# Window row numbers read ahead on SyncE, and the residual of layer 1 loaded tile by tile on ScalarE's queue

## The chip, the cores and the metric

One core of one Trainium2 chip. The metric is the device time of one execution in microseconds; the kernel before took 2402.67 us (median of 3, 2400.47 to 2408.41).

## The reference, cut to what matters

Two graph layers over 6,250 nodes and 106,250 edges sorted by destination. Each normalises the node rows, projects them, gathers a projected row per edge, weighs it with a per-edge product and sums by destination.

```python
h = jnp.maximum(_layernorm(x, axis=-1), 0.0)
x = x + _L0_gnn_ref(h, node_vec1, src, dst, edge_attr_4, edge_attr_12, ...)
h = jnp.maximum(_layernorm(x, axis=-1), 0.0)
x = x + _L1_gnn_ref(h, src, dst, edge_attr_64, edge_attr_4, ...)
# inside each layer
e0, e1 = h0[edge_src], h1[edge_src]        # gather
w = edge_net(edge_features) or edge_query @ tp_weight
agg = jax.ops.segment_sum(products(w, e0, e1, edge_attr), edge_dst, N)
out = skip(x) + linear(agg)                # layer 0: both scaled by node_vec1
```

## The kernel before

A first phase normalises and projects all nodes (50 tiles of 128) and writes the gather table, the residual rows `xs` and zeroed sums to DRAM. The main phase runs layer 0 and then layer 1 in passes of four blocks of 384 edges: GpSimd issues three indirect gathers a block (12 a pass), TensorE computes the edge weights, VectorE multiplies them with the gathered rows into `Pr`, TensorE aggregates with a selection matrix, and a 128-row output product leaves in `sums`. SyncE stores `sums` as four 32-row windows at row numbers that it reads from `base_sb`; windows alternate between two accumulators, and a store waits for the one two blocks ahead of it to land. Three passes later SyncE loads a tile of 91 rows of both accumulators into `accin`, VectorE adds it to the residual `X1`, and in layer 0 the tile is normalised and projected for layer 1. In layer 0 the first matmul of the main phase waits for a chain: SyncE loads `rad_f`, ScalarE and VectorE split it into three bfloat16 parts, SyncE stores and reloads them. VectorE runs in program order, so a wait for `accin` holds the next multiply too.

Of the kernel before, what the change touches and what calls it, by code (L numbers as in the profile page):

```python
# [18 lines left out]
F = S0 + 3 * V1  # L19
# [3 lines left out]
WIN = 32  # L23
CHUNKS = 3
SUP = CHUNKS * P
QUAD = 4
# [93 lines left out]
def gnn_kernel(nc, x, z_t, src_t, dst_t, dst_flat, base_row, y_t, rad_t, rad_q, query_t,  # L120
# [3 lines left out]
    with ctx:  # L124
# [21 lines left out]
        z_sb = sb("z_sb", [P, NT])  # L146
        ident = sb("ident", [P, P])
# [68 lines left out]
        zf_out = sem("zf_out")  # L216

# [13 lines left out]
        def load_node_weights(eng, n, w_in):  # L231

            a0, b0, a1, b1, _, _ = node_and_output_weights(n)
            eng.dma_start(ra[n][:, 0:S0], a0).then_inc(w_in, 16)
            eng.dma_start(ra[n][:, S0:2 * S0], b0).then_inc(w_in, 16)
            for c in range(3):
                rows = slice(c, 3 * (V1 - 1) + c + 1, 3)
                eng.dma_start(rb[n][rows, c * V1:(c + 1) * V1], a1).then_inc(w_in, 16)
                skip = slice((3 + c) * V1, (4 + c) * V1) if n == 0 else slice(3 * V1 + c, 6 * V1, 3)
                eng.dma_start(rb[n][rows, skip], b1).then_inc(w_in, 16)  # L240
# [51 lines left out]
        def first_phase():  # L292
            setup_ctx = ExitStack()
            with setup_ctx:
# [37 lines left out]
                def sync_setup(sp):  # L332
                    sp.wait_ge(zeroed, 1)
                    load_node_weights(sp, 0, w_in[0])

                def sync_next(sp):

                    sp.dma_start(fc1_sb[:, :], w_fc1).then_inc(f_in, 16)
                    sp.dma_start(fc2_sb[:, :], w_fc2).then_inc(f_in, 16)
                    sp.dma_start(tp_sb[:, :], tp_w).then_inc(f_in, 16)  # L340
                    load_output_weights(sp, 0, u_in[0])
                    sp.wait_ge(zeroed, 7)
                    load_node_weights(sp, 1, w_in[1])
                    load_output_weights(sp, 1, u_in[1])
# [117 lines left out]
                def vector_end(dve):  # L462
                    dve.wait_ge(chk_t, 1)
                    dve.tensor_reduce(out=worst1[:, :], in_=tps[0:1, 0:FG], op=ALU.max, axis=AX.X).then_inc(chk, 1)
                    dve.wait_ge(chk, 2)
                    dve.tensor_scalar(flag[:, :], worst1[:, :], 0.0, None, ALU.is_le)
# [4 lines left out]
                               "sync": sync_setup, "sync_next": sync_next, "sync_end": sync_end, "gpsimd_end": gpsimd_end})  # L471


        def node_phase(X, beside):
# [39 lines left out]
            with nc.Block() as block:  # L514
                @block.sync
                def _(sp):
                    def load_x(first, last, done):
                        sp.dma_start(X[:, first * BATCH * F:last * BATCH * F].rearrange("p (t f) -> p t f", f=F),
                                     x[first * BATCH * P:last * BATCH * P, :].rearrange("(t p) f -> p t f", p=P)).then_inc(done, 16)

                    load_x(0, 1, loaded[0])
                    beside["sync"](sp)
                    load_x(1, 2, loaded[1])
                    sp.dma_start(z_sb[:, :], z_t).then_inc(z_in, 16)
                    load_x(2, 4, x_more)
                    load_x(4, NBATCH, x_loaded)
                    beside["sync_next"](sp)
                    sp.dma_start(z_flat.rearrange("(t p) -> p t", p=P), z_t).then_inc(zf_out, 16)

                    def batches(i):  # L530
                        for b in range(2):
                            q = 2 * i + b
                            rows = bass.ds(q * BATCH * P, BATCH * P)
                            sp.wait_ge(row_done, (q + 1) * BATCH)
                            sp.dma_start(table[n][rows, :].rearrange("(t p) f -> p t f", p=P), rows2[:, b, :, :]).then_inc(rows_out[b], 16)
                            sp.dma_start(xs[rows, :].rearrange("(t p) f -> p t f", p=P), x_batch(q)).then_inc(xs_out, 16)
                    rolled(sp, NBATCH // 2, batches, tail=2)
                    for b in range(2):
                        sp.wait_ge(rows_out[b], 8 * NBATCH)
                    sp.wait_ge(xs_out, 16 * NBATCH)  # L540
                    sp.wait_ge(zf_out, 16)
                    beside["sync_end"](sp)
# [130 lines left out]
                def _(act):  # L673
# [23 lines left out]

                    std(0)
# [23 lines left out]
        def main_phase():  # L722
# [26 lines left out]
            x1_in, z1_in, sums_zero1 = sem("x1_in"), sem("z1_in"), sem("sums_zero1")  # L749
# [85 lines left out]
            with main_ctx:  # L835
# [4 lines left out]
                z1 = tmp("z1", [TR, NTILE])  # L840
# [12 lines left out]
                with nc.Block() as block:  # L853

                    @block.sync
                    def _(sp):
                        def layer(L):
# [15 lines left out]
                            def store_sums(i, j):  # L873

                                before = 2 * (j // 2) + j % 2 - 2 if j >= 2 else j + 2
                                start = sp.value_load(base_sb[0:1, bass.ds(QUAD * i + j, 1)], min_val=0, max_val=NPAD - WIN)
                                to = acc[n][j % 2, bass.ds(start, WIN), :]
                                waits_alone(sp, e.sum_done, i + 1, 1)
                                waits_alone(sp, e.sum_out[before], 16 * (i + 1) if j >= 2 else 16 * i, 16)
                                sp.dma_start(to, sums[j * WIN:(j + 1) * WIN, :]).then_inc(e.sum_out[j], 16)  # L880
# [43 lines left out]
                            def quad(i):  # L924
# [7 lines left out]
                                if within(i - 1, 0, NQUAD):  # L932
                                    for j in range(QUAD):
                                        store_sums(i - 1, j)
# [12 lines left out]
                            def drain():  # L947
                                last = NTILE - 1
                                windows_stored(last - 2)
                                load_sums(last - 2)  # L950
                                for j in range(QUAD):
                                    store_sums(NQUAD - 2, j)
# [3 lines left out]
                                for j in range(LAST):  # L956
                                    store_sums(NQUAD - 1, j)
# [31 lines left out]

                        with sp.If(is_windowed(sp)):  # L990
                            layers[0][0]()
                            layers[0][1]()
                            layers[1][0]()
                            layers[0][2]()
                            sp.wait_ge(sums_zero1, ZERO1)
                            layers[1][1]()
                            layers[1][2]()
                        with sp.Else():
                            layers[0][3]()
                            sp.wait_ge(edges[0].tile_out, 16 * NTILE)  # L1000
                            layers[1][3]()
# [6 lines left out]
                    def _(pool):  # L1008
                        def layer(L):
                            n, e = L.n, edges[L.n]  # L1010

                            def gather(i, j):
                                g = QUAD * i + j

                                waits_alone(pool, e.idx_done, g + 1, 1)
# [9 lines left out]
                            def windowed():  # L1025
                                rolled(pool, NQUAD, quad)
# [182 lines left out]
                    def _(act):  # L1209
                        def layer(L):  # L1210
# [46 lines left out]

                            def zero_next(t):
# [3 lines left out]
                            def node_norm(t):  # L1262
                                act.wait_ge(n_shift, t + 1)
                                wait_for(act, n_hT_ps, t)
# [15 lines left out]
                            def quad(i):  # L1280
                                for j in range(QUAD):
# [7 lines left out]
                                    if n == 0 and j == 3 and within(i - LAG - 1, 0, NTILE):  # L1289
                                        zero_next(i - LAG - 1)  # L1290
# [9 lines left out]
                            def windowed():  # L1300
# [7 lines left out]
                                last, t = NSUP - 1, NTILE - 1  # L1308
                                transposed(NQUAD - 2, QUAD - 1)
# [11 lines left out]
                                if n == 0:  # L1321
                                    for u in range(t - 3, t + 1):
                                        zero_next(u)
# [32 lines left out]
                            def tile(t):  # L1356
                                zero_next(t)
# [12 lines left out]
                        act.dma_start(z1[:, :], z_flat[0:TAIL0].rearrange("(t p) -> p t", p=TR)).then_inc(z1_in, 16)  # L1370
                        act.dma_start(X1[:, :].rearrange("p (t f) -> p t f", f=F), xs[0:TAIL0, :].rearrange("(t p) f -> p t f", p=TR)).then_inc(x1_in, 16)
                        for h in range(2):
                            rest = (ROWS - TAIL0) // 3
                            act.dma_start(acc[1][h, TAIL0:ROWS, :].rearrange("(p k) f -> p k f", k=3),  # L1374
                                          zero[0:rest, :].unsqueeze(1).broadcast_to([rest, 3, F])).then_inc(sums_zero1, 16)
# [9 lines left out]
                    def _(dve):  # L1385
                        def layer(L):
# [39 lines left out]
                            def add_half(t, h):  # L1426
# [6 lines left out]
                                if n == 0:  # L1433
                                    last = dve.scalar_tensor_tensor(out=x_t, in0=accin[:, slot(t), h, :], scalar=z1[:, bass.ds(t, 1)], in1=x_t, op0=ALU.mult, op1=ALU.add)
# [167 lines left out]
                        dve.wait_ge(z1_in, 16)  # L1602
                        with dve.If(is_windowed(dve)):
                            layers[0][0]()
                            layers[0][1]()
                            dve.wait_ge(x1_in, 16)
# [4 lines left out]
                        with dve.Else():  # L1611
                            dve.wait_ge(x1_in, 16)
# [50 lines left out]
```

## Time and profile before

| | before |
|---|---|
| time, median of 3 | 2402.67 us (2400.47 to 2408.41) |
| the profiled execution: its time, span | 2391.7 us, 2390.1 us |
| busy PE, DVE, ACT, POOL | 2080.9, 1522.1, 1263.0, 1659.0 us |
| mean DMA rate | 114 GB/s |
| chain that ended last | PE 80%, issue 10% |

The span is that of the one profiled execution, and its slices and rows add up to it, not to the median. "Issue" is time for which the profile names no wait. Busy time of POOL holds the gathers' descriptors; register work and waits between them stand as idle.

### The profile page before, as it was taken

Reading aid. Unit: us, or ns where it says so; the run is one execution under the profiler, and the core shown is the slowest. Engines: PE = TensorE matmul, PEld = TensorE weight load, DVE = VectorE, ACT = ScalarE, POOL = GpSimd, SP = SyncE. Lnnn points to the kernel's source line nnn. Section 1 sums busy time; section 2 is a strip of 40 time slices with the busy share of each in tenths; the row PEclk is TensorE's granted clock in tenths of the full one; section 3 lists DMA queues with packets and bytes.
Section 4 is the critical chain, followed back from the end, with each engine's and each line's share of the span. In section 5 each row is a group of like instructions: output and inputs, shape, how many; then the busy total and the mean of one; then the engine's idle time right before and its main releaser. Section 6 shows DMA issues by size and latency. Waiting matters only on the chain.

```text
span 2390.1 us, 76057 instructions
## 1 busy us (share of the span) xinstructions
PE 2080.9 (87%) x20252; PEld 1492.0 (62%) x20252; DVE 1522.1 (64%) x5133; ACT 1263.0 (53%) x6585; POOL 1659.0 (69%) x1719
## 2 busy tenths in 40 slices
PE   6956888888888888888886999999999999999997
PEld 5745666666666666666664666666666666666665
DVE  4324776677777777777674666666666666666664
ACT  3414455555555555555552555555555555555554
POOL 3124777777777777777772777777777777777773
PEclk9988999999999999999996999999999999999998
DMA  7463444444444444444442344444444444444442
GB/s 175 160 155 87 116 121 124 113 121 124 123 124 124 124 120 121 122 121 121 117 120 60 97 109 104 106 103 106 108 108 107 108 107 105 104 104 106 108 106 71
DMA packets 268830, 272.26 MB, mean 114 GB/s; under 512 B 88529, under 2 KB 230986, under 8 KB 268656
## 3 DMA queue, kind: packets, MB, share of 16 engines
q0 software_dynamic: 82976, 147.77, 25.4%
q1 hardware_dynamic: 159268, 111.55, 16.5%
q10 hardware_dynamic: 26539, 12.40, 2.0%
q8 instruction: 20, 0.33, 0.1%
q14 instruction: 27, 0.21, 0.0%
HBM read 219.47 MB, written 52.05 MB: 114 GB/s over the span
## 4 chain that ended last, share of the span: by engine, by line
PE 80%; issue 10%; ACTq 1%; DMA 1%; ACT 0%; DVE 0%; SPq 0%; POOL 0%; POOLq 0%; DVEq 0%
PE aps L804 28%; PE wps L784 15%; PE wps L782 11%; PE tps L824 8%; PE tps L1094 6%; PE hps L777 3%; PE tps L825 2%; PE tps L1096 2%; PE aps L1120 1%; PE tps L1098 1%; ACTq L1374 1%; PE aps L1119 1%; DMA split_d<-rad_p 0%; PE aps L1110 0%; DMA accin<-acc 0%
## 5 line engine op out<-in xcount | busy, mean ns | idle before, releaser
L1017 POOL DMA_INDIRECT G<-table,idx x1662 | 1622.0, 976 | 594.2 <-issue 457.0
L804 PE MATMUL aps<-Pr,S 128*32 128x160 f32 (+1 forms) x13296 | 712.3, 337 | 133.1 <-issue 125.5
L804 PEld LDWEIGHTS aps<-Pr,S 128*32 128x32 f32 x13296 | 445.5, 110 | 319.1 <-issue 256.7
L791 DVE TENSOR_TENSOR Pr<-wps,G 128x288 f32<-128x288 f32 x1385 | 550.1, 446 | 0.0
L793 DVE TENSOR_TENSOR Pr<-wps,G 128x384 f32<-128x384 f32 x554 | 306.2, 553 | 374.0 <-PE wps L784 237.4
L784 PE MATMUL wps<-tp_sb,query 64*128 64x224 f32 x1662 | 391.3, 369 | 0.0
L1233 ACT ACTIVATE agg_sb<-aps 128x64 f32<-128x64 f32 x554 | 121.9, 220 | 430.9 <-PE aps L804 427.1
L1401 DVE TENSOR_TENSOR S<-eq,meta_sb 128x384 f32<-128x384 f32 x554 | 307.4, 555 | 41.9 <-PE aps L804 31.8
L784 PEld LDWEIGHTS wps<-tp_sb,query 64*128 64x128 f32 x1662 | 291.5, 188 | 62.4 <-issue 46.2
L809 ACT ACTIVATE agg_sb<-aps 32x32 f32<-32x32 f32 x1662 | 312.9, 188 | 19.4
L782 PE MATMUL wps<-fc_sb,hid 100*128 100x192 f32 x1662 | 319.6, 328 | 0.0
L782 PEld LDWEIGHTS wps<-fc_sb,hid 100*128 100x128 f32 x1662 | 281.0, 192 | 0.2
L1094 PE MATMUL tps<-ident,agg_sb 128*96 128x128 f32 (+1 forms) x554 | 175.1, 316 | 92.4 <-issue 86.7
L1094 PEld LDWEIGHTS tps<-ident,agg_sb 128*96 128x96 f32 (+1 forms) x554 | 72.9, 132 | 261.6 <-issue 200.5
L1249 ACT ACTIVATE T<-tps 32x32 f32<-32x32 f32 x1108 | 201.1, 182 | 9.6
L824 PE MATMUL tps<-r,T 96*128 96x160 f32 (+1 forms) x1120 | 198.9, 323 | 2.9 <-ACT T L1249 2.0
L1244 ACT ACTIVATE T<-tps 96x128 f32<-96x128 f32 (+1 forms) x554 | 152.2, 275 | 88.7 <-PE tps L1096 40.1
L824 PEld LDWEIGHTS tps<-r,T 96*128 96x128 f32 (+1 forms) x1120 | 164.4, 198 | 51.0 <-issue 47.1
L814 ACT ACTIVATE agg_sb<-aps 32x64 f32<-32x64 f32 x831 | 166.0, 200 | 0.0
L1393 DVE TENSOR_TENSOR eq<-win,meta_sb 128x96 f32<-128x96 f32 x554 | 138.4, 250 | 5.3
L1436 DVE TENSOR_TENSOR X<-accin,X 91x160 f32 (+1 forms) x138 | 44.3, 321 | 148.9 <-DMA accin<-acc 148.8
L1216 ACT ACTIVATE hid<-hps 100x384 f32<-100x384 f32 x277 | 133.3, 481 | 5.1 <-PE hps L777 4.9
(138 smaller groups left out, 1790.8 us busy)
## 6 DMA issues: line engine op xcount, KB each, us to landing
query<-query_t SPq DMA_DIRECT2D x139, 192.0 KB
G<-table,idx POOLq DMA_INDIRECT x1662
rad<-split_d SPq DMA_DIRECT2D x417, 54.0 KB
accin<-acc SPq DMA_DIRECT2D x138, 113.8 KB
acc<-sums SPq DMA_DIRECT2D x554, 20.0 KB
acc<-zero POOLq DMA_DIRECT2D x20, 400.0 KB, 3.6
acc<-zero ACTq DMA_DIRECT2D x69, 113.8 KB
split_d<-rad_p SPq DMA_DIRECT2D x70, 108.0 KB
```

The source lines that it names most:

```text
L782: return nc.tensor.matmul(out_ap, hid[:, j % 2, c * P:(c + 1) * P], fc2_sb[:, :], start=True, stop=True)
L784: return nc.tensor.matmul(out_ap, query[:, j // 2, e0:e0 + P], tp_sb[:, :], start=True, stop=True)
L791: return dve.tensor_tensor(out_p[:, :, col:col + 3 * V1].rearrange("p c (d v) -> p c d v", d=3), w[:, :, w_col:w_col + V1].unsqueeze(2).br ...
L793: dve.tensor_tensor(out_p[:, :, 0:2 * F].rearrange("p c (h f) -> p c h f", h=2)[:, :, :, 0:S0], w[:, :, 0:2 * S0].rearrange("p c (h f) -> ...
L804: return nc.tensor.matmul(out_ap, s_ap, p_ap[:, cols], start=start, stop=stop, tile_position=tile)
L809: last = act.activation(dst[rows, S0:S0 + V1], src[rows, S0 + c * V1:S0 + (c + 1) * V1], ACT.Copy)
L814: last = act.activation(dst[rows, S0 + V1:F].rearrange("p (m v) -> p m v", m=2), pair, ACT.Copy)
L824: nc.tensor.matmul(sums_ps(), T1[0:L.k1, k, :, :].rearrange("p q w -> p (q w)"), r1[n][0:L.k1, k, :], start=(k == 0), stop=False)
L1017: pool.indirect_dma_start(out=G[:, j, c, :], out_offset=None, in_=table[n][:, :], in_offset=bass.IndirectOffsetOnAxis(ap=idx[:, j, c:c + 1 ...
L1094: nc.tensor.transpose(tps[0:L.k1, 0:P], agg_sb[:, b, 0:L.k1], ident[:, :])
L1249: last = act.activation(T2[k * V1:(k + 1) * V1, j, :], tps[0:V1, P + k * WIN:P + (k + 1) * WIN], ACT.Copy)
L1401: dve.tensor_tensor(S[:, j % 2, :, :, :], eq[:, j % 2, :, :].unsqueeze(2).broadcast_to(shape), meta_sb[:, bass.ds(g * CHUNKS, CHUNKS), 1:5 ...
```

## The change

- The reads of a pass's four row numbers stand together ahead of the wait for `sums` (each stood ahead of its own store).
- The single load of `X1` (3.9 MB) at the opening of the main phase becomes one load a tile, issued on ScalarE's queue two passes ahead of its use; VectorE waits for it tile by tile.
- `z1` (the node scale in tiles of 91) is loaded by SyncE in the first phase, after the first two batches.
- The first four index copies move to the end of the first phase on VectorE.
- `zero_next(t)`, which clears a tile of layer 1's sums, runs four passes earlier; the fill of the rows behind the last tile is dropped (it stays on the general path).
- Half of the first weight loads move from SyncE's queue to ScalarE's.

```diff
+        def load_scalar_weights(eng, n, w_in):      # a0, b0: 2 loads
+        def load_vector_weights(eng, n, w_in):      # a1, b1: 6 loads
...
                 def sync_setup(sp):
-                    sp.wait_ge(zeroed, 1)
-                    load_node_weights(sp, 0, w_in[0])
+                    load_scalar_weights(sp, 0, w_in[0])
+
+                def scalar_setup(act):
+                    act.wait_ge(zeroed, 1)
+                    load_vector_weights(act, 0, w_in[0])
...
                     dve.wait_ge(chk, 2)
+                    dve.wait_ge(big_in, 80)
+                    for j in range(QUAD):
+                        dve.tensor_copy(idx[:, j, :], src_sb[:, j * CHUNKS:(j + 1) * CHUNKS]).then_inc(first_idx, 1)
...
-                    rolled(sp, NBATCH // 2, batches, tail=2)
+                    batches(0)
+                    sp.wait_ge(zf_out, 16)
+                    sp.dma_start(z1[:, :], z_flat[0:NTILE * TR].rearrange("(t p) -> p t", p=TR)).then_inc(z1_in, 16)
+                    with sp.Fori(1, NBATCH // 2) as i:
+                        batches(i)
...
-                            def store_sums(i, j):
+                            def first_row(i, j):
+                                return sp.value_load(base_sb[0:1, bass.ds(QUAD * i + j, 1)], min_val=0, max_val=NPAD - WIN)
+
+                            def store_sums(i, j, start):
 
                                 before = 2 * (j // 2) + j % 2 - 2 if j >= 2 else j + 2
-                                start = sp.value_load(base_sb[0:1, bass.ds(QUAD * i + j, 1)], min_val=0, max_val=NPAD - WIN)
...
                                 if within(i - 1, 0, NQUAD):
+                                    starts = [first_row(i - 1, j) for j in range(QUAD)]
                                     for j in range(QUAD):
-                                        store_sums(i - 1, j)
+                                        store_sums(i - 1, j, starts[j])
...
-                            sp.wait_ge(sums_zero1, ZERO1)
+                            sp.wait_ge(sums_zero1, 16 * NTILE)
...
-                                waits_alone(pool, e.idx_done, g + 1, 1)
+                                if n == 0 and isinstance(g, int) and g < QUAD:
+                                    pool.wait_ge(first_idx, g + 1)
+                                else:
+                                    waits_alone(pool, e.idx_done, g + 1 - (QUAD if n == 0 else 0), 1)
...
+                            def load_x1(t):
+
+                                wait_for(act, x1_in, 16 * t)
+                                act.dma_start(x1_tile(t), xs[tile_rows(t), :]).then_inc(x1_in, 16)
...
+                                    if n == 0 and j == 0 and within(i + 2 - LAG, 0, NTILE):
+                                        load_x1(i + 2 - LAG)
-                                    if n == 0 and j == 3 and within(i - LAG - 1, 0, NTILE):
-                                        zero_next(i - LAG - 1)
+                                    if n == 0 and j == 3:
+                                        zero_next(i)
...
                                 if n == 0:
-                                    for u in range(t - 3, t + 1):
-                                        zero_next(u)
                                     node_norm(t - 1)
...
-                        act.dma_start(z1[:, :], z_flat[0:TAIL0].rearrange("(t p) -> p t", p=TR)).then_inc(z1_in, 16)
-                        act.dma_start(X1[:, :].rearrange("p (t f) -> p t f", f=F), xs[0:TAIL0, :].rearrange("(t p) f -> p t f", p=TR)).then_inc(x1_in, 16)
-                        for h in range(2):
-                            rest = (ROWS - TAIL0) // 3
-                            act.dma_start(acc[1][h, TAIL0:ROWS, :].rearrange("(p k) f -> p k f", k=3),
-                                          zero[0:rest, :].unsqueeze(1).broadcast_to([rest, 3, F])).then_inc(sums_zero1, 16)
...
                                 if n == 0:
+                                    if h == 0:
+                                        dve.wait_ge(x1_in, 16 * (t + 1))
...
-                        dve.wait_ge(z1_in, 16)
                         with dve.If(is_windowed(dve)):
-                            layers[0][0]()
                             layers[0][1]()
-                            dve.wait_ge(x1_in, 16)
```

## Rows read from the trace of the kernel before

**Rows 1.** The chain that ended last, 135 to 225 us: start us, us, what.

```profile
153.33 4.02 ACTq L1371
...
173.91 10.26 ACTq L1374
...
185.53 0.37 ACT rad_p L1221
...
196.94 0.57 PE hps L777
```

**Rows 2.** GpSimd's groups in 220 to 1240 us (layer 0), then 1320 to 2350 us (layer 1).

```profile
line engine op names shapes xcount | busy us, mean ns | idle before us <-releasers
L1017 POOL DMA_INDIRECT G<-table,idx x794 | 773.1, 974 | 247.5 <-issue 218.5 <-DVE idx L1413 29.0
...
L1017 POOL DMA_INDIRECT G<-table,idx x804 | 786.1, 978 | 244.9 <-issue 220.8 <-DVE idx L1413 24.1
```

**Rows 3.** TensorE's waits in the same two windows: total us, times, longest.

```profile
PE aps L804 <- issue: 86.3, 65, 2.9
...
PE aps L804 <- issue: 39.2, 66, 1.5
```

More of the change, by code:

```diff
@@ L146, in gnn_kernel @@
         z_sb = sb("z_sb", [P, NT])
+        z1 = sb("z1", [TR, NTILE])
         ident = sb("ident", [P, P])
@@ L216, in gnn_kernel @@
         zf_out = sem("zf_out")
+        z1_in = sem("z1_in")
+        first_idx = sem("first_idx")
         def keep_clock(count):
@@ L229, in gnn_kernel @@
         NODE_LOADS, OUTPUT_LOADS = 8, 7
-        def load_node_weights(eng, n, w_in):
-            a0, b0, a1, b1, _, _ = node_and_output_weights(n)
+        def load_scalar_weights(eng, n, w_in):
+            a0, b0 = node_and_output_weights(n)[0:2]
             eng.dma_start(ra[n][:, 0:S0], a0).then_inc(w_in, 16)
             eng.dma_start(ra[n][:, S0:2 * S0], b0).then_inc(w_in, 16)
+        def load_vector_weights(eng, n, w_in):
+            a1, b1 = node_and_output_weights(n)[2:4]
             for c in range(3):
@@ L342, in sync_next @@
                     sp.wait_ge(zeroed, 7)
-                    load_node_weights(sp, 1, w_in[1])
+                    load_scalar_weights(sp, 1, w_in[1])
+                    load_vector_weights(sp, 1, w_in[1])
                     load_output_weights(sp, 1, u_in[1])
@@ L470, in first_phase @@
                                "vector_early": radial_weight_parts, "vector_late": vector_late,
-                               "sync": sync_setup, "sync_next": sync_next, "sync_end": sync_end, "gpsimd_end": gpsimd_end})
+                               "scalar": scalar_setup, "sync": sync_setup, "sync_next": sync_next, "sync_end": sync_end, "gpsimd_end": gpsimd_end})
         def node_phase(X, beside):
@@ L540, in _ @@
                     sp.wait_ge(xs_out, 16 * NBATCH)
-                    sp.wait_ge(zf_out, 16)
+                    sp.wait_ge(z1_in, 16)
                     beside["sync_end"](sp)
@@ L696, in table_row @@
                         act.activation(rows2[:, b, r, :], o, ACT.Copy, scale=z_sb[:, bass.ds(t, 1)]).then_inc(row_done, 1)
+                    beside["scalar"](act)
                     std(0)
@@ L748, in main_phase @@
             split_mid, split_lo, split_out = sem("split_mid"), sem("split_lo"), sem("split_out")
-            x1_in, z1_in, sums_zero1 = sem("x1_in"), sem("z1_in"), sem("sums_zero1")
+            x1_in, sums_zero1 = sem("x1_in"), sem("sums_zero1")
             n_stats, n_moments, n_newton, n_shift = sem("n_stats"), sem("n_moments"), sem("n_newton"), sem("n_shift")
@@ L839, in main_phase @@
                 X1 = tmp("X1", [TR, NTILE * F])
-                z1 = tmp("z1", [TR, NTILE])
                 accin = tmp("accin", [TR, 2, 2, F])
@@ L950, in drain @@
                                 load_sums(last - 2)
+                                starts = [first_row(NQUAD - 2, j) for j in range(QUAD)] + [first_row(NQUAD - 1, j) for j in range(LAST)]
                                 for j in range(QUAD):
-                                    store_sums(NQUAD - 2, j)
+                                    store_sums(NQUAD - 2, j, starts[j])
                                 store_tile(last - 3)
@@ L956, in drain @@
                                 for j in range(LAST):
-                                    store_sums(NQUAD - 1, j)
+                                    store_sums(NQUAD - 1, j, starts[QUAD + j])
                                 windows_stored(last)
@@ L988, in _, with zero_rest @@
                         layers = [layer(L0), layer(L1)]
+                        def zero_rest():
+                            for h in range(2):
+                                rest = (ROWS - TAIL0) // 3
+                                sp.dma_start(acc[1][h, TAIL0:ROWS, :].rearrange("(p k) f -> p k f", k=3),
+                                             zero[0:rest, :].unsqueeze(1).broadcast_to([rest, 3, F])).then_inc(sums_zero1, 16)
                         with sp.If(is_windowed(sp)):
@@ L998, in _ @@
                         with sp.Else():
+                            zero_rest()
                             layers[0][3]()
@@ L1025, in windowed @@
                             def windowed():
-                                rolled(pool, NQUAD, quad)
+                                rolled(pool, NQUAD, quad, head=2)
                             def chunk(m):
@@ L1262, in node_norm @@
                             def node_norm(t):
-                                act.wait_ge(n_shift, t + 1)
-                                wait_for(act, n_hT_ps, t)
+                                waits_alone(act, n_shift, t + 1, 1, (n_hT_ps, t))
                                 act.activation(n_hn[:, :], x1_tile(t), ACT.Relu, scale=n_y[:, 3:4], bias=n_sh[:, 0:1]).then_inc(n_norm, 1)
@@ L1308, in windowed @@
                                 last, t = NSUP - 1, NTILE - 1
+                                if n == 0:
+                                    load_x1(t)
                                 transposed(NQUAD - 2, QUAD - 1)
@@ L1356, in tile @@
                             def tile(t):
+                                load_x1(t)
                                 zero_next(t)
@@ L1611, in _ @@
                         with dve.Else():
-                            dve.wait_ge(x1_in, 16)
                             layers[0][4]()
```

## The prediction

> Two stretches matter: the hand-over from the node phase to the edge phase, and the 69 or so passes of each layer.
>
> At the hand-over ScalarE's queue issues the residual's load and then sits in two zero fills; it is only free at 184.17 us [rows 1]. Its first cast waits behind them, begins at 185.53, and the first matmul follows at 196.94, 11.4 us later [rows 1]. The change takes all of this off that queue, so the cast can start once its own load has landed, which I estimate at 156 to 157 us (2.5 us after the phase opens at 153.33). With the same 11.4 us behind it, the first matmul comes at about 168: 28 us earlier.
>
> In the passes SyncE's stores come closer together, so the sums for the residual should arrive about 1 us sooner, and VectorE stalls less. TensorE stood idle before the aggregation for 86.3 us in layer 0 and 39.2 us in layer 1 [rows 3], which tempts to a gain of 90 us. I do not believe it: GpSimd's gathers fill their windows. In layer 0, 773.1 busy plus 247.5 between them is 1020.6 of 1020 us; in layer 1, 786.1 plus 244.9 is 1031.0 of 1030 [rows 2], and nearly every gap is 0.3 us of issue, which nothing in the change shortens. The passes can only use up the lead of the gathers: about 7 us in layer 0 and 4 us in layer 1.
>
> Off the drain of layer 0 come four zero fills and some row reads, about 4 us; the opening loads may give 1. Sum: 28 + 7 + 4 + 4 + 1 = 44 us off 2402.67, so 2359.
>
> The time would end slower if 69 more issues on ScalarE's queue, about 0.4 us each, delayed the packed sums in every pass while the hand-over's loads still queued behind gathers: 2415. The other miss is larger gain: were gathers paced by their consumers, the 90 us would come as well, 2275 (a chance of 1 in 10).
>
> Likeliest 2359 us, range 2338 to 2374; faster by over 0.3%: 0.95, within: 0.03, slower: 0.02.

## The result, and the profile after

The changed kernel takes 2326.84 us (median of 4, 2322.22 to 2332.34) against 2403.91 (median of 4, 2400.47 to 2408.41): a ratio of 0.9679, 95% interval 0.9652 to 0.9706, 77 us less. The forecast was 2359 us in 2338 to 2374: the direction was right, the gain was 1.75 times what was forecast, and the time lies below the range. Of the fourteen runs of the kernel before that were taken beside the experiments, on two chips, five were in a slower state (2437.71 to 2461.49 us, granted clock 0.940 to 0.949) and are left out of the ratios below. The two profiled executions differ by 69.9 us of span (2390.1 and 2320.2); the accounts below are of these two.

| | before | after |
|---|---|---|
| span of the profiled execution (its time) | 2390.1 (2391.7) | 2320.2 (2322.22) us |
| TensorE's mean granted clock | 0.971 | 0.985 |
| first matmul of layer 0's edges | 196.94 | 166.28 us |
| 13th gather starts (the first that waits for a buffer) | 202.8 | 174.0 us |
| from there to the last gather of layer 0 | 1051.6 | 1039.6 us |
| last gather of layer 0 to first gather of layer 1 | 40.6 | 34.8 us |
| first to last gather of layer 1 | 1064.7 | 1045.6 us |
| last gather to the end | 30.5 | 26.2 us |

The lower five rows add up to the span: 28.8 us come from the hand-over, 12.0 from layer 0's passes, 5.8 from the turn between the layers, 19.0 from layer 1's passes and 4.3 from the end, 69.9 in all (differences of the unrounded times).

Chain that ended last, changed kernel, 153 to 167 us (start us, us, what). It answers to [rows 1]:

```profile
159.77 0.37 ACT rad_p L1253
...
161.33 2.08 DMA split_d<-rad_p
...
164.17 2.06 DMA rad<-split_d
...
166.28 0.38 PE hps L796
```

No fill or residual load of ScalarE's queue stands in it, and the two trips to DRAM behind the cast take 2.08 and 2.06 us where they took 5.47 and 3.55.

GpSimd's groups in two windows of the changed kernel, layer 0 (220 to 1180 us) and layer 1 (1270 to 2280 us); it answers to [rows 2]:

```profile
L1049 POOL DMA_INDIRECT G<-table,idx x756 | 730.5, 966 | 230.3 <-issue 217.2 <-DVE idx L1446 13.1
...
L1049 POOL DMA_INDIRECT G<-table,idx x802 | 766.3, 955 | 244.3 <-issue 220.2 <-DVE idx L1446 24.1
```

GpSimd still fills its windows: in layer 0, 730.5 + 230.3 is 960.8 of 960 us, and in layer 1, 766.3 + 244.3 is 1010.6 of 1010. But a gather now takes 966 and 955 ns on the mean, 974 and 978 before. The gap is the same 0.3 us.

TensorE's waits in layer 0 (200 to 1180 us), then layer 1 (1270 to 2280 us), total, times, longest; they answer to [rows 3]:

```profile
PE aps L823 <- issue: 50.5, 66, 2.7
PE aps L823 <- DVE Pr L810: 39.8, 59, 0.9
...
PE aps L823 <- DVE Pr L810: 17.8, 41, 1.5
PE aps L823 <- issue: 3.2, 6, 0.8
```

In layer 0 the stall ahead of the aggregation did not shrink in total, 50.5 + 39.8 us where it was 86.3, but it now comes in 125 pieces of 0.7 us and not in 65 of 1.3. In layer 1 it fell from 39.2 to 21.0 us.

VectorE's waits ahead of its multiply (`Pr`) and its residual sum (`X`) tell what replaced what. Before, layer 0 (220 to 1240 us) and then layer 1 (1320 to 2350 us):

```profile
DVE Pr L793 <- PE wps L782: 95.9, 127, 3.4
...
DVE X L1434 <- DMA accin<-acc: 47.8, 61, 1.2
...
DVE Pr L793 <- issue: 7.5, 4, 3.8
DVE Pr L793 <- DMA G<-table,idx: 1.3, 3, 0.8
...
DVE Pr L793 <- PE wps L784: 232.2, 131, 3.5
DVE X L1436 <- DMA accin<-acc: 128.9, 64, 2.7
```

After (200 to 1180 us, and 1270 to 2280 us):

```profile
DVE Pr L812 <- issue: 162.1, 183, 3.8
DVE Pr L812 <- DMA G<-table,idx: 71.4, 62, 1.3
...
DVE X L1469 <- DMA accin<-acc: 1.5, 3, 1.0
...
DVE Pr L812 <- PE wps L803: 109.6, 69, 2.8
DVE Pr L812 <- issue: 101.7, 74, 3.0
DVE Pr L812 <- DMA G<-table,idx: 76.8, 42, 3.5
...
DVE X L1471 <- DMA accin<-acc: 23.0, 20, 2.0
```

The wait for the accumulator tile is nearly gone in layer 0 (1.5 us) and down from 128.9 to 23.0 in layer 1. The multiply waits less for the edge weights and more for gathered rows; a larger part of its waits, 162.1 and 101.7 us, has no cause that the profile names. SyncE's queue in one pass of layer 0, before and then after (start us, us; "x4" is from the first store's start to the last's end):

```profile
716.69 4.29 SPq L880 DMA_DIRECT2D acc<-sums  x4
721.28 0.34 SPq L885 DMA_DIRECT2D rad_f<-rad_q  x1
...
723.82 0.35 SPq L897 DMA_DIRECT2D accin<-acc  x1
```

```profile
721.48 2.74 SPq L900 DMA_DIRECT2D acc<-sums  x4
724.47 0.34 SPq L905 DMA_DIRECT2D rad_f<-rad_q  x1
...
726.94 0.35 SPq L917 DMA_DIRECT2D accin<-acc  x1
```

The mean of layer 0's passes is 4.31 us for the four stores before and 2.78 after. From the first store to the accumulator load it is 7.1 us before and 5.5 after: 1.7 us earlier (1.1 us in the mean of layer 1's passes, 6.6 and 5.5). A part stays between the stores: in 300 to 1100 us of the changed kernel SyncE waits 22.3 us, 0.4 us a pass, for an earlier store of `sums` to land.

### The profile page after: what moved, and what is told of

The parts are those of the page before. It is cut to its first block, busy times and chain, and to the rows that moved or that the text cites. A ratio compares the mean times of both kernels' runs of the same rounds, so it can differ in the third digit from the quotient of the medians.

```text
span 2320.2 us, 76258 instructions
## 1 busy us (share of the span) xinstructions
PE 2065.8 (89%) x20252; PEld 1482.3 (64%) x20252; DVE 1518.6 (65%) x5133; ACT 1258.0 (54%) x6585; POOL 1633.8 (70%) x1719
## 4 chain that ended last, share of the span: by engine, by line
POOL 32%; issue 25%; PE 23%; DMA 7%; DVE 5%; ACT 1%; POOLq 0%; DVEq 0%; SPq 0%; ACTq 0%
POOL G L1049 32%; PE aps L823 9%; PE wps L803 7%; DMA G<-table,idx 6%; DVE Pr L810 3%; PE tps L843 3%; PE tps L1126 2%; PE wps L801 1%; PE tps L844 1%; PE tps L1130 1%; DVE Pr L812 1%; DVE idx L1446 0%; DMA accin<-acc 0%; POOLq L114 0%; DVE n_st L1476 0%
## 5 line engine op out<-in xcount | busy, mean ns | idle before, releaser
L1049 POOL DMA_INDIRECT G<-table,idx x1662 | 1596.8, 961 | 549.2 <-issue 476.3
L823 PE MATMUL aps<-Pr,S 128*32 128x160 f32 (+1 forms) x13296 | 704.0, 334 | 123.7 <-DVE Pr L810 64.9
L843 PE MATMUL tps<-r,T 96*128 96x160 f32 (+1 forms) x1120 | 193.0, 316 | 2.9 <-ACT T L1281 2.0
L843 PEld LDWEIGHTS tps<-r,T 96*128 96x128 f32 (+1 forms) x1120 | 158.6, 192 | 48.8 <-issue 45.1
L1266 ACT ACTIVATE agg_sb<-aps 32x96 f32<-32x96 f32 x554 | 125.0, 226 | 0.0
```

The source lines that it names most:

```text
L823: return nc.tensor.matmul(out_ap, s_ap, p_ap[:, cols], start=start, stop=stop, tile_position=tile)
L843: nc.tensor.matmul(sums_ps(), T1[0:L.k1, k, :, :].rearrange("p q w -> p (q w)"), r1[n][0:L.k1, k, :], start=(k == 0), stop=False)
L1049: pool.indirect_dma_start(out=G[:, j, c, :], out_offset=None, in_=table[n][:, :], in_offset=bass.IndirectOffsetOnAxis(ap=idx[:, j, c:c + 1 ...
```

## Why gathers differ in length

A gather takes 0.94 to 0.95 us, or up to 1.6. In VectorE's and GpSimd's timelines of the kernel before most of the long ones sit at one place:

```profile
723.21 0.16 DVE L1413 COPY idx<-src_sb 128x3 int32 x1
...
723.27 0.55 DVE L1401 TENSOR_TENSOR S<-eq,meta_sb 128x384 f32<-128x384 f32 x1
723.32 1.32 POOL L1017 DMA_INDIRECT G<-table,idx  x1 [0.30 <-issue]
```

Here a gather starts 0.05 us into the product `S` (0.55 us) and takes 1.32 us. Counted from the 13th gather of each layer 0 and the first of each layer 1 (starts from 0.05 us ahead of that of an `S` to 0.45 us behind it count as inside it; over 1.0 us is long):

| | starts inside S: long / not | starts elsewhere: long / not |
|---|---|---|
| before, layer 0 | 76 / 16 | 27 / 700 |
| before, layer 1 | 55 / 11 | 32 / 733 |
| after, layer 0 | 56 / 8 | 21 / 734 |
| after, layer 1 | 23 / 10 | 29 / 769 |

What VectorE does at the start of a gather sorts the others too. Of the gathers from 200 us on in both kernels that start with at least 0.15 us of a VectorE instruction ahead of them, or with VectorE idle:

| VectorE at the gather's start | long | not |
|---|---|---|
| in `S` (two inputs in SBUF) | 203 | 20 |
| in another product or sum with two inputs in SBUF (`eq`, `X`, `rad_r`, `rad_p`) | 84 | 115 |
| in the multiply `Pr` (`wps` lies in PSUM) | 0 | 922 |
| idle | 0 | 1120 |

The 816 gathers that the table leaves out start in the last 0.15 us of an instruction or in another kind of one; 31 of them are long.

The Trainium skill's page "SBUF — State Buffer", section "SBUF: two separate sides", says that VectorE and GpSimd share a port pair that the one which starts first holds for its whole instruction, and that a VectorE instruction with two SBUF inputs takes it against a GpSimd instruction that reads SBUF. The tables agree with the second part: `S` reads `eq` and `meta_sb`, both in SBUF, and 210 of the 255 gathers that start inside it are long, while none of the 922 that start in `Pr` is. Who starts first does not decide it in the old kernel with two gathers a block, further down: there gathers that start 0.15 us ahead of `S` are long and `S` is not.

## The experiments

**The row reads alone.** The kernel before, with only the four row reads of a pass moved ahead of the wait for the sums.

```diff
 # before.py
+  starts = [first_row(i - 1, j) for j in range(QUAD)]
   for j in range(QUAD):
-      store_sums(i - 1, j)          # reads its row, waits, stores
+      store_sums(i - 1, j, starts[j])
```

> The kernel before, with the row reads alone moved ahead of the wait for the sums. Theory: the reads alone give what the passes gained (gathers of layer 0 from first resumed to last 12 us shorter, of layer 1 19 us shorter) and about 3 us at the turn and the end, so 2404 - 34 = 2370 us, with the first matmul still at about 197 us and the mean gather of layer 1 near 957 ns instead of 979. Rival: the gathers got shorter through the other parts (the residual in tiles, the earlier zero fills); then this kernel stays at 2398 to 2404 us, with a mean gather of 979 ns.

Measured: 2352.96 us (2347.19 to 2354.57), 51 us below the kernel before in the result above, which was not measured beside it, and 0.9715 of the runs of before on its own chip (interval 0.9618 to 0.9811, wide because those ran from 2397 to 2430 us). The theory's direction, 17 us more than it asked for by the medians; the profiled spans differ by 37.2 us (2390.1 and 2352.9), near the 34 of the theory. First matmul at 197.05, gathers of layer 0 over 1041.5 us, turn 35.6, gathers of layer 1 over 1047.0 with a mean of 0.957 us, end 25.8. So the reads alone are enough for most of what the passes gained (10.1 of 12.0 and 17.6 of 19.0 us), 5.0 of the turn's 5.8 and all of the end's 4.3. The rival is out.

**The row reads put back.** The changed kernel, each read again ahead of its own store.

> The changed kernel, with each row read put back ahead of its own store. Theory: only the hand-over's gain and the shorter turn between the layers are left, 2327 + 32 = 2359 us; first matmul at about 166 us, mean gather of layer 1 back at about 979 ns, the four stores of a pass about 4.3 us apart again instead of 2.8. Rival (other parts shortened the passes): 2327 to 2333 us, mean gather 957 ns.

Measured: 2357.49 us (2355.76 to 2358.02), as expected to 2 us, 31 above the changed kernel (34.9 by the profiled spans). First matmul at 165.78; the four stores of a pass take 4.3 us again; layer 1's gathers over 1072.6 us at a mean of 0.988 us, its passes 15.54 us long, turn 39.4, end 29.7. Layer 0's gathers took 1040.5 us, however, about as long as after (1039.6), against the theory: in layer 0 the rest of the change shortens them by 11.1 us without the reads, as the reads do by 10.1 us without the rest, and what part of the rest does it was not isolated. VectorE's wait for the accumulator tile is back in both layers (240 to 1150 us, and 1360 to 2200 us):

```profile
DVE X L1465 <- DMA accin<-acc: 47.1, 58, 1.1
...
DVE X L1467 <- DMA accin<-acc: 116.4, 54, 2.4
```

**S reduced to one column.** The kernel before; in the rolled passes the product `S` is replaced by a copy of one column, so its values there are stale.

```diff
-  dve.tensor_tensor(S[:, j % 2, :, :, :], eq..., meta_sb..., ALU.mult).then_inc(e.S_done, 1)
+  dve.tensor_copy(S[:, j % 2, 0, 0, 0:1], eq[:, j % 2, 0, 0:1]).then_inc(e.S_done, 1)   # in the loop
```

> The kernel before, with the selection product S (128x384, 0.55 us on VectorE) replaced in the rolled passes by a copy of one column, so S is stale there and the sums are not the reference's. Theory: a gather is stretched when it starts inside S, so with S gone nearly no gather of the rolled passes is over 1.0 us (191 of 1662 were) and their mean falls from 977 to about 948 ns. If the gathers also set the pace, the time falls by their 50 us of excess to about 2355 us. Rival (the gathers are stretched by DMA traffic of other queues): still about 190 long gathers, mean about 975 ns, and a time that falls only by what a lighter VectorE gives.

Measured, in one run: 75 gathers over 1.0 us where there were 191, and their time over 0.945 us summed 15.3 us where it was 53.7; the mean was 956 ns in layer 0 and 952 in layer 1. GpSimd's group in 1320 to 2350 us, to be read beside the 978 ns of [rows 2]:

```profile
L1017 POOL DMA_INDIRECT G<-table,idx x769 | 732.0, 952 | 299.0 <-issue 188.5 <-DVE idx L1416 70.2 <-DMA table<-n_rows 40.4
```

So `S` stretches most of the long gathers, against the rival; "nearly none" was too much: of the 75 left, 72 start inside a VectorE instruction with two inputs in SBUF, 33 of them the sum of the accumulator tile into `X`. With `S` small, GpSimd's slack also shows as waits: in layer 1, 55 of 819 gathers start more than 0.35 us after the one before has ended, 25.4 us in all beyond the usual 0.3 us gap; in the kernel before none of 819 did. The time went the other way, to 2484.6 us: TensorE's granted clock fell in layer 0 (columns: stretch, us, busy us of PE, PEld, DVE, ACT, POOL with counts, granted clock, DMA share, GB/s):

```profile
405.04:424.44 19.40, 16.93 (x123) 11.94 (x125) 8.18 (x35) 7.58 (x34) 11.32 (x13) 0.65 0.39 98
507.12:524.44 17.32, 14.89 (x150) 11.08 (x149) 9.57 (x40) 8.52 (x40) 12.24 (x14) 0.90 0.45 112
650.00:1100.00 450.00, 398.80 (x3873) 294.00 (x3865) 249.62 (x1048) 222.46 (x1023) 301.50 (x317) 0.87 0.43 110
```

Of 62 passes of layer 0, 29 took over 16.5 us. So its time says nothing on the pace of the gathers; why the clock fell more often with a lighter VectorE stayed open.

**Two gathers a block instead of three**, in the kernel before and in the changed one; the last third of `G` stays as the first pass left it.

```diff
-  for c in range(CHUNKS):
+  for c in range(CHUNKS if isinstance(i, int) and i == 0 else CHUNKS - 1):
       pool.indirect_dma_start(out=G[:, j, c, :], ...)
...
-  dve.wait_ge(e.gathered[j], 16 * CHUNKS * (i + 1))
+  dve.wait_ge(e.gathered[j], 16 * (2 * (i + 1) + 1))
```

In the kernel before:

> The kernel before with two gathers a block instead of three (the third third of G stays as the first pass left it, so the sums are not the reference's): 8 gathers a pass need 10 us of GpSimd, so gathers can't set the pace. Theory now: before the change the passes were paced by the late accumulator load that holds VectorE and so TensorE; GpSimd's slack did not show as waits, because a gather that starts right behind an index copy starts inside the product S and is stretched. So the passes stay at about 15.4 to 15.5 us and the time at 2390 to 2430 us, as before. Rival, the prediction's theory (gathers were the floor before too): the passes of both layers fall to TensorE's own work and the time falls by at least 40 us, to 2360 or less.

Measured: 2375.43 us (2372.83 to 2376.93), between the theory's 2390 and the rival's 2360. That is 28 us below the 2403.91 of above, which was not measured beside it, and 0.9781 (0.9679 to 0.9883) of the runs on its own chip, a gain of 28 to 78 us, so the time alone does not part the two. The passes do: layer 1's did not shrink at all, 15.59 us against 15.39; layer 0's fell from 15.54 to 15.21 us, and 0.18 of these 0.33 us are the six slow passes of the kernel before that are told of below, of which this run has none.

In the changed kernel:

> The changed kernel with two gathers a block instead of three (part of G stays as the first pass left it, so the sums are not the reference's). Theory now: after the change gathers do set the pace, at 12 x 1.25 = 15.0 us a pass, and without that floor TensorE's own work does: about 14.1 us a pass in layer 0 and 14.85 in layer 1, so 2327 - 62 - 15 = 2250 us. Rival (gathers set the pace in neither kernel, TensorE's chain does): 2315 to 2330 us. The difference of the two kernels of this call would be about 150 us by the theory and stay at about 77 by the rival.

Measured: 2223.41 us (2216.29 to 2229.59), 103 us below the changed kernel and 27 below the 2250 of the theory (the ratio to the kernel before is 0.915, 0.9049 to 0.9251); passes of 14.08 us in layer 0 and 14.85 in layer 1, as it had them. The kernel before and the changed one, each with two gathers a block, differ by 152 us, as the theory had it. Leaving gathers out also takes away their transfers; that this is not what shortened the passes is argued from the kernel before, where the same cut left layer 1's as they were. GpSimd's groups, the kernel before with two gathers (1320 to 2270 us), then the changed one (1320 to 2170 us):

```profile
L1017 POOL DMA_INDIRECT G<-table,idx x489 | 506.8, 1036 | 446.6 <-DVE idx L1413 348.3 <-issue 98.3
```

```profile
L1049 POOL DMA_INDIRECT G<-table,idx x457 | 448.9, 982 | 402.4 <-DVE idx L1446 309.8 <-issue 92.6
```

Now GpSimd does wait for index copies, and even so its mean gather is longer (1036 ns). The gathers that waited are not the long ones: they start 0.3 us behind the end of `S` and take 0.95 us. The long ones, one a pass, follow another gather with the usual gap and start 0.15 us ahead of `S`, whose 0.55 us stay as they were. From VectorE's and GpSimd's timelines of the kernel before with two gathers:

```profile
1700.93 1.17 DVE L791 TENSOR_TENSOR Pr<-wps,G 128x288 f32<-128x288 f32 x3
...
1701.94 1.68 POOL L1017 DMA_INDIRECT G<-table,idx  x1 [0.30 <-issue]
...
1702.09 0.55 DVE L1401 TENSOR_TENSOR S<-eq,meta_sb 128x384 f32<-128x384 f32 x1
```

Mean pass, from the starts of SyncE's accumulator loads (62 passes of layer 0; 1400 to 2150 us in layer 1):

| | layer 0 | layer 1 |
|---|---|---|
| before | 15.54 us | 15.39 us |
| changed | 15.20 | 15.09 |
| row reads alone | 15.22 | 15.10 |
| row reads put back | 15.32 | 15.54 |
| before, two gathers | 15.21 | 15.59 |
| changed, two gathers | 14.08 | 14.85 |

## Why the prediction was right in direction and too small

**Main cause of what was measured.** Two things. First, the single load of the 3.9 MB residual and two zero fills no longer stand on ScalarE's queue ahead of the first cast, which gives 28.8 of the 69.9 us between the two profiled executions, at the hand-over; the trace shows the cast behind them before and free of them after, and with the row reads put back the first matmul of the edges still came at 165.78 us, not 196.94. Second, the row reads: read ahead of all four stores of a pass, they leave SyncE's stores 1.5 us closer together (2.74 us for the four, not 4.29), so the accumulator tile comes sooner and VectorE waits 23.0 us for it in layer 1, not 128.9. That alone, put into the old kernel, took it from 2403.91 to 2352.96 us (not measured side by side; it is 0.9715 of the old kernel's runs on its own chip, 0.9618 to 0.9811), and put back out of the new one cost 31 us (2357.49). By the profiled executions the reads alone give 37.2 of the other 41.1 us, in the passes, the turn between the layers and the end. For layer 1, the turn and the end the two runs agree. Layer 0's 12.0 us are less clear: without the reads the rest of the change still gives 11.1 of them, and what in it does so is open.

**The hand-over: 28 us forecast, 28.8 measured** (30.7 at the first matmul). The forecast took the cast's start as soon as its own load lands plus an unchanged 11.4 us chain. In fact the first phase ended 4.9 us later than before (the flag is written at 152.40 us, not 147.50; a wait of ScalarE for the table's store grew from 6.2 to 15.2 us), but the chain behind the cast shrank to 6.5 us, 4.1 of them its two trips through DRAM, which had taken 9.0 with the residual's load and the fills issued ahead of them. The two misses nearly cancel: that 28 came so close is luck.

**The opening loads: 1 us forecast.** The first matmul of all came 2.7 us earlier (12.57, not 15.28), and the first phase still ended 4.9 us later. That is a loss, and it stands inside the hand-over's sum.

**The passes: 7 and 4 us forecast, 12.0 and 19.0 measured. This is the step that failed:** "GpSimd's gathers fill their windows", so "the passes can only use up the lead" that gathers had over their consumers, which was put at 7 and 4 us without a row behind it. The stores came closer by 1.5 us, where about 1 was forecast; what that would give was held to a floor that did not lie there. The row did add up to the window (in layer 1, 786.1 us of gathers and 244.9 between them are 1031.0 of 1030 us), but only the 0.3 us gaps in it are fixed. The gathers' own 978 ns were not: they hold stretches of up to 0.6 us where a gather started inside VectorE's product `S`. The reading that fits is that a gather which gains on its consumer comes to start right behind the index copy, that `S` follows that copy at once and the gather is held until it has fallen back, so that GpSimd's slack was booked as busy time of stretched gathers and not as a wait. Two counts of layer 1 support it: in the old kernel none of 819 gathers waited beyond the usual gap, and with `S` cut to one column 55 did, 25.4 us in all. Unstretched, 12 gathers need 12 x 1.25 = 15.0 us a pass, not 15.4. With a third of the gathers left out the old kernel's passes of layer 1 stayed at 15.6 us, so gathers did not set the pace there; the late accumulator tile did (128.9 us of waits in layer 1, still 131 us with a third of the gathers out). In layer 0 the two limits lay within 0.3 us of each other (15.54 us a pass, 15.21 with a third of the gathers out, and six slow passes told of below make up 0.18 of the difference).

**The idea of a floor was right, and is where the gain ended.** TensorE's stalls ahead of the aggregation were 125 us, of which the forecast priced 90 for its rival, and only 31 us came back from the passes. In the changed kernel the multiply waits for gathered rows 71.4 and 76.8 us, where it waited 1.3 in layer 0, and with a third of the gathers left out the kernel drops from 2326.84 to 2223.41 us: passes of 14.08 and 14.85 us instead of 15.20 and 15.09. The rival with 2275 us, gathers paced by their consumers before and after, was half right: so it was before in layer 1, and not after. The slower rival, 2415 us from 69 more issues on ScalarE's queue, did not show: an issue of the residual's tiles takes 0.34 us, and the passes got shorter.

**The turn and the end: 4 us forecast, 10.1 measured.** 5.8 came between the layers, where four zero fills and row reads were said to leave, and 4.3 behind the last gather, which was not forecast apart. With the row reads alone moved, and the fills where they were, the two gave 5.0 and 4.6. A consumer that is not late has less left to do when gathers stop; that is argued, not isolated.

**The granted clock was not in the forecast.** In the kernel before, 6 of 62 passes of layer 0 took 17 to 18 us. Two of them beside neighbours (columns: stretch, length, busy us of TensorE's matmuls, its weight loads, VectorE, ScalarE and GpSimd with counts, granted clock, DMA share, GB/s):

```profile
413.90:428.90 15.00, 12.92 (x148) 9.63 (x147) 11.17 (x40) 8.09 (x38) 11.34 (x13) 1.00 0.46 123
428.90:446.00 17.10, 15.03 (x150) 11.29 (x149) 11.19 (x41) 8.56 (x40) 13.14 (x14) 0.90 0.43 115
446.00:463.20 17.20, 15.01 (x150) 11.37 (x149) 11.19 (x41) 8.54 (x40) 12.99 (x14) 0.90 0.46 116
463.20:478.50 15.30, 13.28 (x150) 9.88 (x149) 11.20 (x40) 8.45 (x40) 11.60 (x13) 1.00 0.46 119
```

The same 150 matmuls keep TensorE busy 15.0 us instead of 13.3, at a mean clock of 0.90: in part of the pass it ran at the lower of its two levels. The six passes cost about 11 us over the others, nearly as much as layer 0's gathers gained. The changed kernel has none, nor has the old one with the row reads alone moved; the changed one with the reads put back has seven of 16.6 to 17.0 us at 0.90 again, though its gathers of layer 0 took no longer. Ahead of the aggregation TensorE pauses once a pass for 1.3 us in these two kernels (86.3 us over 65 pauses in the old one in layer 0; 68.7 over 52 in 300 to 1100 us with the reads put back), and twice a pass for 0.7 us in the changed one, 90.3 us in all. But the old kernel with a third of the gathers out pauses once for 1.2 us (57.1 over 49) and has no such pass, so that the pauses let the clock fall is a guess that fits and was not isolated. The medians differ by 77 us and the profiled times by 69.5, because the profiled execution of the old kernel was 12 us under its median and that of the changed one 5 us; whether the clock made that difference is not shown.

## What to carry to other kernels

An engine that fills its window is a floor only for the part of its time that is its own work: look at the spread of the instruction's length, take the shortest as the floor, and ask what the longer ones overlap with. Before two stalls are priced, leave out a third of the suspected bottleneck's work: if the pass doesn't move, it was no bottleneck. And reads or register work that stand between dependent transfers on a queue belong into the queue's idle time, even where the queue as a whole has time to spare (SyncE waited a quarter of the time in layer 0 and 42% in layer 1 of the old kernel).

## What the hardware showed that was not expected

- A gather issued by GpSimd that starts inside a 0.55 us VectorE product with both inputs in SBUF takes up to 1.6 us instead of 0.95; of 255 such starts, 210 were over 1.0 us, of 3045 others 109. With one of VectorE's inputs in PSUM none of 922 was, nor was any of 1120 that started with VectorE idle.
- A gather that starts 0.15 us ahead of that product is held as well, and longer: in layer 1 of the old kernel with a third of the gathers left out, 63 such gathers took 1.69 us on the mean, and the product its usual 0.55.
- The kernel before took from 2397 to 2461 us in the fourteen runs beside the experiments, on two chips, and its time followed its mean granted clock: 2396.99 us at 0.966, 2422.30 at 0.954, 2430.05 at 0.953, 2461.49 at 0.940, about 2 to 2.5 us for each 0.001. The changed kernel with two gathers a block stayed within 2216 to 2230 us at 0.985 to 0.988.
